# Self-attention: the maxima matmuls of two heads issued together once two ring banks are free

## The edit

When the model has a "max" item of an even head at the front of the ring's queue, its earliest start is now the later of the times at which this item's bank and the next item's bank come free. Nothing else is changed: the semaphores on the chip wait as before, and only the order that `weave` puts down can differ.

```diff
--- before.py
+++ after.py
@@ -506,6 +506,8 @@
                     choices.append((max(pe, pair_free[pair], rows_ready[ci]), 1, "score"))
             if head:
                 ready = max(pe, bank_free[ring_n % self.RING])
+                if head[0] == "max" and self.tiles[head[1]][4] % HR == 0:
+                    ready = max(ready, bank_free[(ring_n + 1) % self.RING])
                 if head[0] == "out":
                     ready = max(ready, copied[head[1]])
                 choices.append((ready, 0, "ring"))
```

## The computation

```python
def _L0_attn_ref(x, w_qkv, w_out, b_out):
    B, T, C = x.shape                 # 1, 2048, 256
    H, D = (16, 16)
    qkv = jnp.einsum('btc,fc->btf', x, w_qkv)
    q, k, v = jnp.split(qkv, 3, axis=-1)
    ...                               # to (B, H, T, D)
    att = jnp.einsum('bhqd,bhkd->bhqk', q, k) * D ** (-0.5)
    causal = jnp.tril(jnp.ones((T, T), dtype=bool))
    att = jnp.where(causal[None, None], att, jnp.float32(-jnp.inf))
    att = jax.nn.softmax(att, axis=-1)
    out = jnp.einsum('bhqk,bhkd->bhqd', att, v)
    ...
    return jnp.einsum('btc,oc->bto', out, w_out) + b_out
x = x + _L0_attn_ref(_layernorm(x, axis=-1), ...)
```

## Baseline

| | |
|---|---|
| median of three runs | 1215.03 us |
| the profiled execution, its own time | 1218.63 us |
| its span in the profile | 1216.8 us |
| mean granted TensorE clock | 0.915 |
| PE busy | 1084.0 us (89%) |
| VectorE (DVE) busy | 783.6 us (64%) |
| ScalarE (ACT) busy | 674.7 us (55%) |
| maxima matmuls, L649 | 640, 219.3 us busy |
| reductions of maxima, L735 and L739 | 384 and 256 instructions, 242.3 and 113.6 us busy |
| exponentials, L713 | 320, 270.5 us busy |

### One profiled run, no edit

The page is one execution under the profiler, slowest core; times in us unless marked ns, Lnnn a source line. Parts: engine busy times, 40 slices in busy tenths (PEclk is TensorE's granted clock), DMA queues, the critical chain, the costliest instruction groups (busy, mean ns, idle before and its releaser), DMA issues. The chain is left out here.

```text
span 1216.8 us, 18378 instructions
## 1 busy us (share of the span) xinstructions
PE 1084.0 (89%) x6617; PEld 630.9 (52%) x6617; DVE 783.6 (64%) x1814; ACT 674.7 (55%) x828; POOL 261.3 (21%) x297
## 2 busy tenths in 40 slices
PE   6889999999999999864799999797549999999997
PEld 4654443444444344354699999695433344343443
DVE  5669898888888888259555565475953344344443
ACT  4641476667766677643233333223137888878884
POOL 0001010011111111344400000215503443444443
PEclk9876699999999999887799999896559999999998
DMA  3000000000000000041100000004455455546542
GB/s 106 1 9 1 1 1 1 2 2 2 2 1 2 1 3 2 2 137 57 46 0 0 0 0 0 11 1 114 99 128 124 105 115 126 125 104 147 113 105 69
DMA packets 24619, 56.71 MB, mean 47 GB/s; under 512 B 4990, under 2 KB 15870, under 8 KB 20350
## 3 DMA queue, kind: packets, MB, share of 16 engines
q1 hardware_dynamic: 24544, 55.74, 18.7%
HBM read 46.02 MB, written 3.15 MB: 40 GB/s over the span
## 5 line engine op out<-in xcount | busy, mean ns | idle before, releaser
L713 ACT ACTIVATE att_prob<-att_banks 128x1024 f32<-128x1024 f32 (+3 forms) x320 | 270.5, 897 | 166.7 <-PE att_banks L671 165.5
L1667 ACT ACTIVATE ffn_hid<-ffn_banks 128x1024 f32<-128x1024 f32 x256 | 243.0, 1028 | 52.0 <-PE ffn_banks L1620 52.0
L735 DVE TENSOR_REDUCE att_pmax<-att_banks 128x1 f32<-128x512 f32 x384 | 242.3, 683 | 26.8 <-PE att_banks L649 25.7
L649 PE MATMUL att_banks<-keep_kst,keep_qst 62*128 62x512 f32 (+3 forms) x640 | 219.3, 482 | 10.9 <-DVE att_pmax L739 3.6
L649 PEld LDWEIGHTS att_banks<-keep_kst,keep_qst 62*128 62x128 f32 x640 | 102.2, 198 | 178.6 <-DVE att_pmax L735 106.5
L1681 DVE SCALAR_TENSOR_TENSOR keep_v<-ffn_banks,keep_b,keep_attn 128x512 f32<-128x512 f32 x128 | 96.1, 751 | 147.6 <-PE ffn_banks L1628 128.1
L1611 POOL TENSOR_TENSOR keep_v<-keep_v 128x512 f32<-128x512 f32 x96 | 123.4, 1286 | 211.7 <-DVE keep_v L1681 207.1
L1620 PE MATMUL ffn_banks<-keep_stack,keep_w 98*128 98x512 f32 x512 | 154.1, 424 | 9.9 <-ACT ffn_hid L1667 6.7
L685 PE MATMUL att_banks<-att_prob,keep_vh 128*32 128x512 f32 (+3 forms) x1280 | 153.9, 555 | 0.1
L671 PE MATMUL att_banks<-keep_qst,keep_kst 64*128 64x512 f32 (+3 forms) x640 | 148.0, 404 | 5.5 <-ACT att_prob L713 5.4
L640 POOL TENSOR_SCALAR_AFFINE_SELECT att_prob<-att_prob 128x256 f32<-128x256 f32 x128 | 51.3, 406 | 459.1 <-ACT att_prob L713 457.8
(11 more groups left out here) (225 smaller groups left out, 1566.8 us busy)
## 6 DMA issues: line engine op xcount, KB each, us to landing
keep_attn<-scratch_gates SPq DMA_DIRECT2D x128, 256.0 KB, 4.7
keep_stack<-route_th SPq DMA_DIRECT2D x32, 128.0 KB, 2.4
keep_attn<-in_x SPq DMA_DIRECT2D x4, 512.0 KB, 7.7
keep_x<-in_x SPq DMA_DIRECT2D x4, 512.0 KB, 7.6
keep_stack<-route_tl SPq DMA_DIRECT2D x16, 128.0 KB, 2.3
out<-keep_x SPq DMA_DIRECT2D x4, 512.0 KB, 6.3
keep_wf<-in_ctx SPq DMA_DIRECT2D x1, 1664.0 KB, 7.2
keep_wf<-in_ctxT SPq DMA_DIRECT2D x1, 1602.0 KB, 9.9
```

The source lines that it names most:

```text
L649: return pe.matmul(banks[:, bank, 0:width], qst[rows, at(query(g, h, qb * P), P)], kst[rows, at(key(g, h, c * CH), width)], start=True, st ...
L713: act.activation(prob[:, k % plan.SLOTS, heads, off:CH], banks[:, 2 * pair:2 * pair + 2, off:CH], ACT.Exp, scale=SCALE).then_inc(exp_done, 1)
L735: return dve.tensor_reduce(out, banks[:, bank, 0:width], AX.X, ALU.max)
L1667: act.activation(hid[:, first:first + len(own), :], banks[:, A + UB * (j % AS):A + UB * (j % AS) + len(own), :], ACT.Gelu).then_inc(gelu_d ...
```

## Measured

New time over old: 1.0257, so slower.

The changed kernel took 1244.33 us (median of four runs, 1243.6 to 1249.48), the kernel before beside it 1215.43 us (1211.34 to 1217.01). The ratio is 1.0257, with a 95% interval of 1.0225 to 1.0289: slower by some 29 us. The profiled execution has a span of 1241.8 us at a mean granted clock of 0.895, where it was 1216.8 us at 0.915. The last copy of attention outputs (ACT, L721 before and L723 after) starts at 523.6 us before and at 554.1 us after, 30.5 us later, so the whole loss lies in self-attention; what comes behind it was 5.5 us shorter in the profiled execution of the changed kernel, and no run says why.

What follows compares the result with a forecast made beforehand. The prediction took VectorE and TensorE as both nearly full in self-attention, at 2.69 us per step. Two steps taking 6.1 us against 5.4, or 0.37 us per step over 80 steps, add 30 us: 1244 us, between 1203 and 1284.

Steps and rivals of the forecast that it cites:

- the pairs themselves bring about 0: In full flow of self-attention: two maxima already start together after the values, so pairing removes about 0 us.
- The loop values, first maxima, reduction, last maxima: TensorE's closed loop in full flow, 2.69 us per step, as long as before if the order keeps four maxima.
- The strongest way to the other side: Four maxima per step kept as two concurrent pairs; up to half of VectorE's idle 0.22 us saved, 15 us, 1200 us.
- values pass the pair by about 10 ns: In the order's model, values come up some 10 ns before the second bank is free, so they go first.
- Three pairs in two steps: In full flow, two steps hold three pairs of maxima in place of four and take about 4.9 us.
- The left-over maxima at 0.62 us each: Two maxima left over per two steps, done later when scores wait for their rows of maxima, 0.62 us each.
- the 80 steps: Steps counted on to lose 0.37 us each, of some 140 after the opening: 30 us.
- The clock, named but not priced: Stretches of maxima alone called poor for the rest: granted clock 0.66 between 100 and 150 us, 1.00 in full flow.

## Review

### Why the prediction was right

The forecast was 1244 us, between 1203 and 1284; the kernel took 1244.33 us against 1215.43. The direction and the mechanism were forecast; the agreement to a microsecond is luck, as two terms of the sum were off in opposite ways.

**The main cause.** The change made the kernel 29 us slower because it lets scores and values pass the maxima, and not because two maxima are issued as a pair. The rule holds a pair of maxima back, in the model that fixes the order, until two banks are free; by then the values can start, and the model takes them first. 72 maxima are then left over, for stretches at the borders between chunks in which no step of scores and values is under way, and the next chunk's scores wait for them; before there were none outside the opening. With the same pairs put by hand into the old order, and no maxima left over, the kernel took 1211.66 us against 1213.17 (ratio 0.9996, 0.9976 to 1.0015). With the pairs of full flow taken apart and the left-over maxima kept, it took 1250.49 us.

**That the pairs themselves bring about 0 was right.** The loop values, first maxima, reduction, last maxima was forecast to stay as it is. With pairs put by hand into the old order a step takes 2.70 us as before, VectorE still idles 0.22 us, and the last maxima still wait 0.52 us for a bank. The strongest way to the other side, 15 us gained from concurrent pairs, did not come: TensorE waits for VectorE to free that bank as it did before.

**That values pass the pair by about 10 ns was right.** The program that fixes the order still puts down 66 gaps with two maxima when the second bank is allowed 12 ns more, and 39 at 15 ns. Allowing 20 ns, and nothing else, left 39 such gaps between values, and cut the left-over maxima from 72 to 22, and the time from 1244.33 to 1229.03 us. A near tie in a rough model decided over some 15 us on the chip. That run also shows a thing that the forecast did not have: full flow was whole again, but maxima were still left over at the borders between chunks, and half of the loss stayed there.

**Three pairs in two steps was right; their time was mis-sized.** Two steps, one with two maxima and one with four, were put at 2.69 + (2.69 - 0.51) = 4.9 us, and took 1.90 + 2.70 = 4.60: without a second pair the values wait neither for a bank nor for that pair's issue. A short step saves 0.80 us, not 0.51. But in a chunk of 16 steps six gaps are short, where the forecast had eight.

**The left-over maxima at 0.62 us each were mis-sized the other way.** The forecast had two maxima left over for each two of 80 steps, 80 in all or 49.6 us; the count was close (72 with no step under way), but no reason was given for the 80 steps. The price was low. At the border behind the second chunk of 16 steps 12 maxima are left over, with six more between the first scores and the first values, and the border grew from 4.85 to 13.16 us, 8.3 us more. The reason is when the next chunk's scores can start: VectorE copies out their rows of maxima 5.9 us behind the last values (226.70 against 220.81), as the maxima they are made from were left over, where it did so 5.8 us ahead of them before (213.50 against 219.31). After the change the border has 8.8 us without scores or values (220.81 to 229.60), and then 4.4 us until the pipeline of scores, exponentials and values has filled again, in which VectorE is largely idle (1.63 of the 4 us from 232 to 236 us are busy).

**The clock, named but not priced, took a part.** TensorE's granted clock fell to 0.50, that is 1.2 GHz, in the stretch of maxima alone and stayed there through the first steps, whose values took 1.93 us against 1.07. With added matmuls of 128 rows that kept it at 2.4 GHz over the first borders, first to last values of a chunk of 16 steps took some 1.7 us less, but the chunk with its border still 47.17 us, against 47.98 in the changed kernel and 42.39 before. The Trainium skill, "TensorE: Matmul & The Clock Gate", Part 1, section "What's actually happening", says that "the default state is throttled, and activity releases the throttle". The traces agree in part: the clock was 1.00 through a border where scores and values go on (before the change) and 0.50 through one with maxima alone, though TensorE was not idle there: it was busy for 3.68 of the 4 us ahead of the fall and for 3.00 of the next 4. The clock's share over the whole kernel was not isolated: the run with the added matmuls came out at 1269.21 us, and its clock fell again between 350 and 450 us (0.83 and 0.90).

**The sum.** The forecast comes to 40 short steps at 0.51 us saved, 20.4 us, and 80 left-over maxima at 0.62 us lost, 49.6 us: 29 us. Measured over the twelve chunks of 8, 12 and 16 steps, the steps became 27.0 us shorter (322.0 to 295.0) and the borders 57.8 us longer (44.1 to 101.9): 30.8 us. Both were larger than forecast, by 7 and 8 us, and the errors cancel. They do not cancel chunk by chunk: the four chunks of 16 steps, forecast at 5.9 us each, lost 3.6, 5.6, 5.6 and 0.1 us.

### What to carry to other kernels

Where a greedy model fixes an order, a rule that makes one kind of work wait does not only delay it: it hands the engine to whatever is next in line, and what is passed over comes back in a lump, and what depends on it waits. Count in the new order, before anything is run, how much of each kind lies between the items of the others, and look for ties of a few nanoseconds in the model. If two items are to stand side by side, rearrange the finished order and keep the counts, rather than change when the model may pick them.

### What the runs showed of the hardware

- Two maxima of two heads, in different row halves of TensorE, issued as a pair or with scores between them, made no difference to the step: 1.90 us with the pair, and 1.89 us without it where no exponential was waited for (2.11 and 2.30 us where the second scores waited 0.38 and 0.57 us for one). A step with four maxima took 2.70 us both ways, as a bank's release by VectorE closes that loop (0.52 us of waiting).
- At a border with maxima alone the clock fell from 1.00 to 0.50 whether or not three matmuls of 62 rows by 512 columns were added behind every second of them; the addition held it some 4 us longer. With matmuls of 128 rows by 512 columns in their place, and some more of them up to the chunk's first values, it stayed at 1.00 from 150 to 350 us, but not between 350 and 450 us (0.83 and 0.90). Whether the rows or the number of added matmuls made the difference was not tested.
